# The final norm inside the slice stage, and the slice sums with tokens stationary

### What is the reference?

```python
h = layernorm(h, norm_w, norm_b)            # the final norm of the tower
# a class row is put in front of each image; then h = h + slice_attention(_layernorm(h)):
fx_mid = (x @ Wfx.T + bfx)                  # per head, 8 heads of 64
slice_logits = (x_mid @ Wslice.T + bslice) / temperature
slice_weights = softmax(slice_logits, axis=-1)          # 32 slices per head
slice_norm = slice_weights.sum(axis=2)                  # over the tokens
slice_token = einsum('bhnd,bhnm->bhmd', fx_mid, slice_weights)
slice_token = slice_token / (slice_norm[:, :, :, None] + 1e-05)
q, k, v = (slice_token @ W.T for W in (Wq, Wk, Wv))
attn = softmax(einsum('bhmd,bhkd->bhmk', q, k) * scale, axis=-1)
out_slice = einsum('bhmk,bhkd->bhmd', attn, v)
out_x = einsum('bhmd,bhnm->bhnd', out_slice, slice_weights)
return out_x.reshape(B, N, 512) @ Wout.T + bout
```

### What does the change do?

The final norm loses its own stage. Its parts are put into `slice_step` and run four to eight pairs ahead: the statistics of pair p+8 (and, with them, those of the slice norm of pair p+4) at the end of DVE's step, one power for both norms on GpSimd, the shift of pair p+7 on DVE, the scaling of pair p+7 (`last_norm`) at the end of ACT's step, weight and bias of pair p+6 on GpSimd; the bias was on DVE. The scaled values go to a buffer of their own, fzt. Eight lead-in steps (p from -8) stand in place of two.

The weighted sums over the tokens now have x1e as the stationary operand and Lw as the moving one, so they come out with the values on the partitions, and the four PE transposes of `second_sumsT` and the product Tp are gone. The sum of the weights (snorm) no longer comes from a column of ones: it is accumulated by ACT while it copies the turned weights to wT, now in four copies of 198 columns. The division by it moves behind the token product, as a product of `pre` and `srec`.

```diff
--- before.py
+++ after.py
@@ -133,6 +138,7 @@
         gmx = sb("gmx", [TT, 4 * SH])
         gsum = sb("gsum", [TT, 4 * SH])
         grec = sb("grec", [TT, 4 * SH])
+        snorm = sb("snorm", [128, 4])
         seps = sb("seps", [128, 4])
         srec = sb("srec", [128, 4])
         rmx = sb("rmx", [128, 4])
@@ -164,7 +170,7 @@
         idxrow = sb("idxrow", [1, 2 * GI], mybir.dt.uint32)
         zz = x1e[:, :, :, 0:DIM]
         wT = lb("wT", [128, 2, 2, W2])
-        Tp = lb("Tp", [128, 4, DIM + 1])
+        pre = lb("pre", [128, 4, SD])
         TpT = lb("TpT", [128, 512])
         tok = lb("tok", [128, 4, SD])
         tokT = lb("tokT", [128, 256])
@@ -173,9 +179,18 @@
...
+        fzt = lb("fzt", [TT, 2, 2, 2, DIM])
...
+        def inside(p):
+            return not isinstance(p, int) or 0 <= p < NPAIR
+
+        def window(p):
+            if not inside(p + 4) and not inside(p + 8):
+                return None
+            return slice(0 if inside(p + 4) else 4, 8 if inside(p + 8) else 4)
...
@@ -636,57 +646,62 @@
...
+            def both_rstd(p, b):
+                s = p + 8
+                part = window(p)
+                pool.wait_ge(norm_var_eps, START + s + 1)
+                if inside(p + 2):
+                    pool.wait_ge(sl_normed, START + s - 5)
+                if inside(p + 6):
+                    pool.wait_ge(fin_normed, START + s - 1)
+                nc.gpsimd.tensor_tensor(nrstd[:, b, part], nve[:, b, part], half8[:, part], ALU.pow).then_inc(norm_rstd, 1)
+
             def last_weight(p, b):
                 pool.wait_ge(fin_normed, START + p + 1)
-                four = x1e[:, b, :, 0:DIM].rearrange("p (i t) d -> p i t d", i=2)
-                nc.gpsimd.tensor_tensor(four, four, wnorm[:, :, :].unsqueeze(1).to_broadcast([TT, 2, 2, DIM]),
+                nc.gpsimd.tensor_tensor(fzt[:, b, :, :, :], fzt[:, b, :, :, :], wnorm[:, :, :].unsqueeze(1).to_broadcast([TT, 2, 2, DIM]),
                                         ALU.mult).then_inc(fin_weighted, 1)
 
...
-            def slice_step(p, b, A=True):
+            def last_bias(p, b):
+                pool.wait_ge(fin_weighted, START + p + 1)
+                nc.gpsimd.tensor_tensor(H[:, ds(p * 4, 4), :].rearrange("p (i t) d -> p i t d", i=2), fzt[:, b, :, :, :],
+                                        bnorm[:, :, :].unsqueeze(1).to_broadcast([TT, 2, 2, DIM]),
+                                        ALU.add).then_inc(fin_done, 1)
+
+            def slice_step(p, b):
 
                 f = p + 2
                 lv = Lw[:, b, :, :].rearrange("p t (h m) -> p (t h) m", m=SM)
...
+                if inside(f):
+                    pool.wait_ge(sl_normed, START + f + 1)
+                    nc.gpsimd.tensor_tensor(H[:, ds(f * 4, 4), :], H[:, ds(f * 4, 4), :],
+                                            borow[:, :].unsqueeze(1).to_broadcast([TT, 4, DIM]), ALU.add).then_inc(sl_bias_in, 1)
+                    pool.wait_ge(sl_max, START + f + 1)
+                    nc.gpsimd.tensor_tensor(lv, lv, gmx[:, :].unsqueeze(2).to_broadcast([TT, 4 * SH, SM]),
+                                            ALU.subtract).then_inc(sl_shifted, 1)
+                if inside(p + 6):
+                    last_weight(p + 6, b)
+                if inside(f):
+                    pool.wait_ge(sl_sum_inverted, START + f + 1)
+                    nc.gpsimd.tensor_tensor(lv, lv, grec[:, :].unsqueeze(2).to_broadcast([TT, 4 * SH, SM]),
+                                            ALU.mult).then_inc(sl_weights, 1)
+                if inside(p + 6):
+                    last_bias(p + 6, b)
+                if window(p):
+                    both_rstd(p, b)
+            for p in range(-8, 0):
+                slice_step(p, p % 2)
+            with pool.Fori(0, NPAIR // 2 - 4) as r:
                 for b in (0, 1):
                     slice_step(2 * r + b, b)
...
@@ -1000,101 +1015,75 @@
...
...
+            def weight_start():
+                dve.wait_ge(w_in, 16 * 16)
+                nc.vector.reciprocal(rtemp[:, :], rtemp[:, :])
+                nc.vector.tensor_copy(bxw[:, :, :], bx[:, :].unsqueeze(2).to_broadcast([SD, SH, TT])).then_inc(w_dv, 1)
+
+            def both_stats(p, b):
+                s = p + 8
+                part = window(p)
+                dve.wait_ge(norm_meanvar, START + s - 1)
+                if inside(p + 4):
+                    dve.wait_ge(fin_done, START + p + 5)
+                    for t in range(4):
+                        last = nc.vector.bn_stats(nst[:, b, t, :], H[:, ds((p + 4) * 4 + t, 1), :].rearrange("p a d -> p (a d)"))
+                if inside(p + 8):
+                    for t in range(4):
+                        last = nc.vector.bn_stats(nst[:, b, 4 + t, :], H[:, ds((p + 8) * 4 + t, 1), :].rearrange("p a d -> p (a d)"))
+                last.then_inc(norm_stats, 1)
+                if inside(p + 2):
+                    dve.wait_ge(sl_normed, START + s - 5)
+                if inside(p + 6):
+                    dve.wait_ge(fin_shift, START + s - 1)
+                dve.wait_ge(norm_stats, START + s + 1)
                 nc.vector.memset(spare3[:, b:b + 1], 0.0)
...
+                for t in range(part.start, part.stop):
+                    last = nc.vector.bn_aggr(nmv[:, b, t, :], nst[:, b, t, :])
+                last.then_inc(norm_meanvar, 1)
+                dve.wait_ge(norm_rstd, START + s - 1)
+                dve.wait_ge(norm_meanvar, START + s + 1)
+                nc.vector.tensor_scalar(nve[:, b, part], nmv[:, b, part, 1], EPS, None, ALU.add).then_inc(norm_var_eps, 1)
 
             def last_shift(p, b):
-                dve.wait_ge(fin_rstd, START + p + 1)
+                dve.wait_ge(norm_rstd, START + p + 1)
                 dve.wait_ge(fin_normed, START + p - 1)
-                nc.vector.scalar_tensor_tensor(out=fshift[:, b, :], in0=mv[:, b, :, 0], scalar=-1.0, in1=rstd[:, b, :],
+                nc.vector.scalar_tensor_tensor(out=fshift[:, b, :], in0=nmv[:, b, 4:8, 0], scalar=-1.0, in1=nrstd[:, b, 4:8],
                                                op0=ALU.mult, op1=ALU.mult).then_inc(fin_shift, 1)
 
...
...
+            def weight_products():
+                dve.wait_ge(w_dv, 1)
+                dve.wait_ge(w_pe, 1)
...
 
...
             def first_b(p, b):
 
                 dve.wait_ge(sl_normedT, START + p - 1)
                 dve.wait_ge(sl_sums, START + p - 1)
-                norm_out(p, b, x1e[:, b], sl_rstd, sl_normed)
+                dve.wait_ge(norm_rstd, START + p + 5)
+                for t in range(4):
+                    last = nc.vector.tensor_scalar(x1e[:, b, t, 0:DIM], H[:, ds(p * 4 + t, 1), :].rearrange("p a d -> p (a d)"),
+                                                   nmv[:, b, t, 0:1], nrstd[:, b, t:t + 1], ALU.subtract, ALU.mult)
+                last.then_inc(sl_normed, 1)
 
...
@@ -1118,27 +1107,23 @@
 
             def second_a(p):
 
-                dve.wait_ge(sl_sums, START + p + 1)
-                tv = ps[:, 3:5, 0:2 * (DIM + 1)].rearrange("p b (c n) -> p b c n", n=DIM + 1)
-                nc.vector.tensor_scalar(seps[:, :].rearrange("p (b c) -> p b c", b=2), tv[:, :, :, DIM], 1e-5, None,
-                                        ALU.add).then_inc(sl_norm_eps, 1)
+                dve.wait_ge(sl_weightsT_in, START + p + 1)
+                nc.vector.tensor_scalar(seps[:, :], snorm[:, :], 1e-5, None, ALU.add).then_inc(sl_norm_eps, 1)
                 dve.wait_ge(sl_norm_eps, START + p + 1)
                 nc.vector.reciprocal(srec[:, :], seps[:, :]).then_inc(sl_norm_inverted, 1)
+
+            def second_b(p):
+
+                dve.wait_ge(sl_tokens, START + p + 1)
+                for k in range(4):
+                    last = nc.vector.scalar_tensor_tensor(out=pre[:, k, :], in0=bfx[:, k % 2, :], scalar=snorm[:, k:k + 1],
+                                                          in1=ps[:, 4, k * SD:(k + 1) * SD], op0=ALU.mult, op1=ALU.add)
+                last.then_inc(sl_mean, 1)
+                dve.wait_ge(sl_mean, START + p + 1)
                 dve.wait_ge(sl_norm_inverted, START + p + 1)
-                dve.wait_ge(sl_meanT, START + p)
-                dve.wait_ge(sl_tokens_in, START + p)
-                nc.vector.tensor_tensor(Tp[:, :, :].rearrange("p (b c) n -> p b c n", b=2), tv,
-                                        srec[:, :].rearrange("p (b c) -> p b c", b=2).unsqueeze(3)
-                                        .to_broadcast([128, 2, 2, DIM + 1]), ALU.mult).then_inc(sl_mean, 1)
-
-            def second_b(p):
-
-                dve.wait_ge(sl_tokens, START + p + 1)
                 dve.wait_ge(sl_tokensT, START + p)
-                for k in range(4):
-                    last = nc.vector.scalar_tensor_tensor(out=tok[:, k, :], in0=bfx[:, k % 2, :], scalar=Tp[:, k, DIM:DIM + 1],
-                                                          in1=ps[:, 4, k * SD:(k + 1) * SD], op0=ALU.mult, op1=ALU.add)
-                last.then_inc(sl_tokens_in, 1)
```

(143 more changed lines are left out.)

32 lines of the change are left out of this document (1 added, 31 removed).

### Where does the old version spend its time?

One profiled execution on the slowest core, in us unless ns is written; L12 is line 12 of the kernel. 1 busy time (PEld: TensorE's weight loads), 2 busy tenths in 40 slices (PEclk: granted clock), 3 DMA queues, 4 the chain that ended last, 5 costly groups with the idle time before them and its releaser, 6 DMA issues.

```text
span 6527.7 us, 206765 instructions
## 1 busy us (share of the span) xinstructions
PE 6207.1 (95%) x61266; PEld 5002.7 (77%) x61266; DVE 5362.0 (82%) x17428; ACT 4583.9 (70%) x9664; POOL 2314.3 (35%) x2000
## 2 busy tenths in 40 slices
PE   8999999999999999999999999999999944999989
PEld 8977777777777777877777777777777733888855
DVE  2288888877888888888888877888888788888865
ACT  2277777776777777777777777777777764555564
POOL 0122222255222222632222236222222676555532
PEclk9999999999999999999999999999999976999989
DMA  8744444402444443044444411444444000000002
GB/s 252 248 137 128 128 131 128 127 3 70 128 129 131 128 130 85 0 114 131 128 128 132 128 42 28 134 132 128 128 132 117 0 13 0 0 0 0 0 18 65
DMA packets 561797, 617.08 MB, mean 95 GB/s; under 512 B 86708, under 2 KB 511792, under 8 KB 561648
## 3 DMA queue, kind: packets, MB, share of 16 engines
q1 hardware_dynamic: 561650, 615.31, 33.6%
HBM read 394.32 MB, written 220.60 MB: 94 GB/s over the span
## 4 chain that ended last, share of the span: by engine, by line
PE 91%; issue 3%; DVE 3%; ACT 1%; POOL 1%; POOLq 0%; DVEq 0%; ACTq 0%
PE ps L1686 14%; PE ps L1661 14%; PE ps L1701 13%; PE ps L1849 7%; PE ps L1840 5%; PE ps L1595 4%; PE ps L1727 4%; PE ps L1633 3%; PE ps L1742 3%; PE ps L1628 3%; PE ps L1626 3%; PE ps L2028 2%; PE ps L1926 2%; PE ps L1939 2%; PE ps L1674 1%
## 5 line engine op out<-in xcount | busy, mean ns | idle before, releaser
L1336 ACT ACTIVATE U<-ps 99x396 f32<-99x396 f32 x4096 | 1996.3, 501 | 747.8 <-PE ps L1686 697.5
L808 DVE TENSOR_REDUCE mx<-ps 99x2 f32<-99x394 f32 x4096 | 2205.4, 562 | 225.5 <-PE ps L1661 194.5
L1686 PE MATMUL ps<-QK 112*99 112x198 f32 x8192 | 1575.4, 284 | 10.4 <-ACT QK L1326 6.7
L1661 PE MATMUL ps<-QK 96*99 96x198 f32 x8192 | 1572.9, 284 | 4.5 <-DVE mx L808 4.3
L544 POOL TENSOR_TENSOR arstd<-ave,half 99x4 f32<-99x4 f32 x256 | 260.9, 1019 | 2988.9 <-DVE ave L779 2988.9
L1661 PEld LDWEIGHTS ps<-QK 96*99 96x99 f32 x8192 | 1056.5, 167 | 327.8 <-issue 199.6
L1686 PEld LDWEIGHTS ps<-QK 112*99 112x99 f32 x8192 | 1042.1, 166 | 299.8 <-issue 144.3
L1701 PE MATMUL ps<-U 99*32 99x198 f32 (+1 forms) x16384 | 957.0, 339 | 0.2
L538 POOL TENSOR_TENSOR rstd<-ve,half 99x4 f32<-99x4 f32 x448 | 461.3, 1030 | 673.0 <-DVE ve L741 501.4
L1701 PEld LDWEIGHTS ps<-U 99*32 99x32 f32 (+1 forms) x16384 | 390.9, 109 | 217.9 <-ACT U L1336 2.1
L1849 PE MATMUL ps<-w,U 128*99 128x128 f32 x4096 | 489.7, 273 | 0.0
(11 more groups left out here) (190 smaller groups left out, 11210.6 us busy)
## 6 DMA issues: line engine op xcount, KB each, us to landing
parts_d<-parts SPq DMA_DIRECT2D x256, 792.0 KB, 3.3
QK<-parts_d SPq DMA_DIRECT2D x1536, 99.0 KB, 2.3
QK<-parts_d SPq DMA_DIRECT2D x3072, 49.5 KB, 2.1
U<-in_patches SPq DMA_DIRECT2D x128, 588.0 KB, 4.6
out_h<-H SPq DMA_DIRECT2D x128, 96.0 KB, 1.8
w<-in_fc_w SPq DMA_DIRECT2D x8, 128.0 KB
wqkv<-in_qkv_w SPq DMA_DIRECT2D x4, 192.0 KB
wc<-in_conv_w SPq DMA_DIRECT2D x1, 384.0 KB
```

The lines of the kernel that those rows point to most:

```text
L808: nc.vector.reduce_max(mx[:, qt, 2 * t:2 * t + 2], bank(S_BANK + u % 2, TT, W2).rearrange("p (e m) -> p e m", e=2)[:, :, 0:VT], AX.X).then ...
L1336: nc.scalar.activation(PT[:, v, :], bank(T_BANK + v % 2, TT, W2), ACT.Exp, scale=SCALE).then_inc(probs_ready, 1)
L1661: last = nc.tensor.matmul(ps[0:TT, S_BANK + u % 2, e * NT:(e + 1) * NT], QK[0:96, b, t, 0, jj * NT + qt * TT:jj * NT + (qt + 1) * TT], QK[ ...
L1686: last = nc.tensor.matmul(ps[0:TT, T_BANK + v % 2, e * NT:(e + 1) * NT], QK[0:112, sb_, t, 1 + e, sj * NT + kt * TT:sj * NT + (kt + 1) * T ...
```

### How long did it take before?

| | |
|---|---|
| time, median of 3 runs | 6529.19 us (6521.71 to 6531.81) |
| profiled execution | 6529.77 us, span 6527.7 us |
| busy, whole span | PE 6207.1 us (95%), DVE 5362.0 (82%), ACT 4583.9 (70%), GpSimd 2314.3 (35%) |
| chain of work that ended last | PE 91% |
| final norm, 5400 to 5450 us (50 us) | PE 0, DVE 45.3, ACT 31.3, GpSimd 41.5 us busy; granted PE clock 0.50 |
| slice stage, 5800 to 5850 us (50 us) | PE 47.35, DVE 44.4, ACT 26.2, GpSimd 25.1 us busy; granted PE clock 1.00 |
| one pair of the slice stage | 12.06 us (gmx starts at 5999.70 and again at 6011.76 us) |

### What was predicted before the run?

It took a ring of DVE and ACT work, with PE 95% busy, to set the slice stage's pace. From 6529 us, 143 go with the final norm and 210 come in the pairs: 6596 us, range 6530 to 6690.

### What happened to the run time?

The kernel now needs 0.79% more time.

| | before | after |
|---|---|---|
| median time | 6526.06 us (6521.71 to 6531.81, 4 runs) | 6578.82 us (6573.62 to 6580.45, 4 runs) |
| profiled span | 6527.7 us | 6577.5 us |
| last tower addition ends, to the first Gs | 213.8 us | 76.1 us |
| first Gs to last Gs, 63 pairs further | 756.9 us (12.01 a pair) | 948.6 us (15.06 a pair) |
| last Gs to the end of the span | 262.7 us | 263.7 us |

The ratio is 1.0079, with a 95% interval of 1.0066 to 1.0091: 0.8% slower. Between the two spans 137.7 us went with the final norm's stage and 191.7 us came in the slice stage. The tower was 5.3 us shorter in the profiled run after, the end 1.0 us longer: 49.7 us in all, and the two spans differ by 49.8 us.

A forecast was written before the change was run, and what follows sets the result against it.

The forecast's parts named there:

- a ring of waits through DVE and ACT: Slice stage: DVE and ACT work, along with PE busy 95% of the time, sets the pace of 12.06 us per pair.
- four transposes less on PE: Slice stage: PE loses 0.66 us of work, which buys nothing, as it then waits for Gs.
- The gain: Separate final norm removed: of 179 us before the slice stage an estimated 36 us remain, so about 143 us go.
- The main cost: DVE's queue in the slice stage: second_a waits for ACT's copies ahead of gmx and Gs, 5.4 us where 3.1 stood.
- The statistics: Slice stage: eight more small DVE operations per pair, said to lie in DVE's idle time.
- The four copies with sums: ACT's copies to wT, 198 columns each: 1.8 us together, set from 0.39 us for an accumulating activation of 128 columns.
- The stretch from ET to Gs: Slice stage, ET through wT, seps, srec and gmx to Gs: 5.4 us together where 3.1 stood.
- The stretch from Gs to rmx: DVE in the slice stage: 0.6 us more for tok's product and last_shift, 0.5 us for waits on GpSimd.
- The clock: PE: longer gaps could lower its granted clock and lengthen its parts of each pair; no size given.
- the forecast 15.5 us: Time of one pair in the slice stage after the change, 3.4 us more than before; 59 pairs add 200 us.
- Its strongest other side: Slice stage: copies overlap to 1.2 us, DVE never waits for GpSimd; pair 14.2 us, time near 6510 us; faster: chance 0.13.

### Why was the prediction right in direction, and what it mis-sized?

The prediction said slower, 6596 us, for a measured 6578.8 us. Point by point:

- **What bounds the stage.** It said that a ring of waits through DVE and ACT sets the time of a pair, not PE's amount of work, and that four transposes less on PE (0.66 us a pair) would buy nothing. So it came: PE had 60498 instead of 61266 matmuls in the trace (12 fewer a pair, four of them the transposes, eight from the sums) and then waited 2.4 us a pair for Gs. But PE has a leg in that ring. In the kernel before, ET waited 1.68 us for PE's transposes of Sm, so the 3.37 us from rmx to ET were PE's and not ACT's, and in a kernel with the new sums alone, without last_norm on ACT, they were 3.31 us.
- **The gain.** It put the removed stage at 143 us, and 137.7 us went.
- **The main cost.** It said that second_a, which now waits for ACT's copies to wT, stands in DVE's queue ahead of gmx and Gs and holds them. This is the main cause of the measured loss. With its two small instructions (seps and srec) moved behind Gs, and nothing else changed, the kernel took 6472.4 us, 106 us less than the changed kernel and 55 us less than the one before. The pair went from 15.06 to 13.51 us.
- **The split.** With the old sums and the norm inside, the kernel took 6475.4 us: the norm's move alone is 52 us faster than before. With the new sums alone it took 6710.9 us, 184 us slower. The two do not add up, as the norm's additions (1.5 us a pair with the old sums) lie within waits that the new sums make (0.17 us a pair on top of them). DVE waited for the copies 2.9 us a pair with the new sums alone and 1.6 us in the changed kernel, and for PE's scores 0.9 and 0.15 us.
- **The statistics.** They were put at nothing, as they would lie in DVE's idle time. In the changed kernel they do: behind them DVE, at seps, still waits 1.6 us a pair for the copies. With the old sums they do not: ET to the end of Gs took 4.6 and 4.0 us in two pairs, for 3.15 before, and DVE was busy 91% of the time.
- **The term that was mis-sized.** The four copies with sums were put at 1.8 us; they took 1.38 us (6013.51 to 6014.89 us), one starting every 0.31 us. The estimate began from 0.39 us for 128 columns of the exponentials; the copies take less for 198 columns, and why is not shown. The stretch from ET to Gs therefore took 4.70 us, and not 5.4.
- **The stretch from Gs to rmx.** 1.1 us were added there for the product for tok, for last_shift and for a wait on GpSimd. In a pair of the changed kernel's trace (6001.91 to 6009.29 us) it is 1.74 us (7.38 for 5.64 us), and 1.40 us in the pair ahead of it, where PE runs at its full clock. The two errors have opposite signs, 0.7 us too much behind ET and 0.3 to 0.6 us too little here, and that they offset each other in the forecast of the pair is luck. fshift, a product of 99x4, took 1.23 us in place of 0.15: it starts while GpSimd multiplies fzt by the weight and ends with it (6004.43 and 6004.41 us). The Trainium skill, "SBUF — State Buffer", section "Who interferes with whom", says that a DVE instruction with two SBUF inputs contends with a GpSimd instruction that reads SBUF, and that the order of issue decides which of the two is blocked. The trace agrees: fshift came second and waited, and with the weight moved elsewhere in GpSimd's order it took 0.15 us.
- **What had no price in the sum.** The clock was named as a risk only. PE's granted clock fell from 1.00 to 0.91 in the stage, and where needless matmuls in PE's gap kept it at 1.00 the kernel was 22.6 us faster, 14.69 us a pair for 15.06. At full clock the steady pairs take 14.8 us on average, 0.7 us less than the forecast 15.5 us; in the changed kernel they take 15.15 us, so the lower clock gives back about half of that.
- **Its strongest other side** wanted a pair of 14.2 us and 6510 us, from short copies and no wait for GpSimd. By the forecast's own terms that is 15.5 less 0.6 and 0.5, 14.4 us, and a time near 6530 us, not 6510. The copies were nearly that short (1.38 for 1.2 us). But the wait came in every pair: 46 fshift with a mean of 1227 ns in the stretch from 5500 to 6200 us. With the weight moved out of its way the pair still took 14.88 us, since PE's path at the lower clock was then the longer one in many pairs. With that and the full clock together it took 14.01 us, and the kernel 6510.3 us; that this meets the 6510 us above is chance.

The sum by the measured terms: 137.7 us less ahead of the first Gs, 63 pairs at 3.04 us more (191.7), the end 1.0 more, the tower of this run 5.3 less, which gives 49.7 us, for 49.8 us between the two spans and 52.8 us between the medians. The forecast was 67 us more.

What stays open is how much of the 106 us belongs to the clock, which came back to 0.99 by itself when the wait for the copies was gone: filled alone it is worth 22.6 us, but beside the other wait the two are not additive.

### What carries over to other kernels?

Where several pairs are in flight and each engine takes its operations in a fixed order, ask of every operation whose releaser changes what stands behind it in the queue: here two instructions of 0.17 and 0.18 us with a later releaser delayed the two that PE was waiting for. Put an operation into a queue at the place where its input is ready, not where its old form stood. And test two suspected waits together as well as one by one, when two engines' paths end at the same time: 15 and 23 us alone were 69 us together.

### What did the hardware show beyond what was expected?

- With a gap of 2.4 us on PE in each pair of 15 us the granted clock was 0.91 over the stage, where it was 1.00 before. It did not fall within the gap: in one pair (Gs ends at 6001.9 us) it was 0.50 from 6003 to 6006 us, about 1 us after PE had taken up its work behind the gap, and 1.00 from 5987 to 6002 and from 6007 to 6017 us. The same eight matmuls took 1.04 us at the upper level and 1.91 us in that stretch, and the pair ahead, with the same gap, had no such stretch. Twelve needless matmuls in the gap brought the clock to 1.00. The Trainium skill, "TensorE: Matmul & The Clock Gate", section "What's actually happening", says that the clock has two levels only, 1.2 and 2.4 GHz; the trace agrees in that 0.91 is a mean over stretches at 1.00 and at 0.50.
- The contention of DVE and GpSimd works both ways and moves rather than vanishes: GpSimd's multiplication of fzt by the weight took 1.45 us where it started during DVE's product for tok, and 1.27 us where it was moved away from it. With seps behind Gs, it was seps (1.20 us in place of 0.17) that waited for GpSimd's subtraction, and fshift went back to 0.15 us.
